# Attention loop of a fused block: TensorE takes the key steps four at a time, and eight slots hold exponentials

### What is the reference?

```python
# x: (2, 1024, 128); 16 heads of 8
x = x + gated_recurrence(layernorm(x))
x = x + experts(layernorm(x))
x = x + attention(layernorm(x))
x = x + experts(layernorm(x))

def attention(x):
    Q, K, V = x @ Wq.T + bq, x @ Wk.T + bk, x @ Wv.T + bv     # split into 16 heads of 8
    Q, K = rope(Q, K)
    scores = einsum("bhqd,bhkd->bhqk", Q, K) / sqrt(8)
    attn = softmax(scores, axis=-1)
    return heads_joined(einsum("bhqk,bhkd->bhqd", attn, V)) @ Wo.T + bo
```

### Which lines change?

The slots for exponentials go from 4 to 8 (two more tiles, free at that time, are used), and the loop of TensorE goes over four steps at a time: four pairs of scores with two units of maxima between them, then the values of four steps. The transposition of a pass's maxima (`max_turn`) moves from behind the values of steps 0 and 1 to between the second and the third pair of scores of the pass's first group. On ScalarE the copy of the last pass's sums (`sums_out`) moves from behind the first exponential of a pass to behind the fourth, after `neg_max`. The two PSUM banks of the scores, and `scores(s)` waiting for exponential s-2, stay.

```diff
-        PR = [... for t in (X3S, PRD)]
+        PR = [... for t in (X3S, PRD, XM, Y)]
...
-        SLOTS = 4
+        SLOTS, BATCH = 8, 4
...
         def exponentials(s):
-            return PR[s // 2 % 2][:, s % 2 * PH:(s % 2 + 1) * PH, :]
+            return PR[s // 2 % (SLOTS // 2)][:, s % 2 * PH:(s % 2 + 1) * PH, :]
...
             for s in range(STEPS):
                 exps(act, s)
-                if s % TB == 0 and s:
-                    sums_out(act, s // TB - 1)
                 if s % TB == TURN_AT + 2 and s // TB + 1 < PASSES:
                     neg_max(act, s // TB + 1)
+                if s % TB == TURN_AT + 2 and s >= TB:
+                    sums_out(act, s // TB - 1)
...
-            for s in range(2):
+            for s in range(BATCH):
                 scores(pe, s)
-            for s in range(0, STEPS, 2):
-                if s + 2 < STEPS:
-                    scores(pe, s + 2)
-                for u in units_of(s):
-                    max_unit(pe, u)
-                if s + 3 < STEPS:
-                    scores(pe, s + 3)
-                if sums_turned_at(s) is not None:
-                    sums_turn(pe, sums_turned_at(s))
-                values(pe, s)
-                values(pe, s + 1)
-                if s % TB + 1 == TURN_AT and s // TB + 1 < PASSES:
-                    max_turn(pe, s // TB + 1)
+            for s in range(0, STEPS, BATCH):
+                for i in range(BATCH):
+                    if s % TB == 0 and i == 2 and s // TB + 1 < PASSES:
+                        max_turn(pe, s // TB + 1)
+                    if s + BATCH + i < STEPS:
+                        scores(pe, s + BATCH + i)
+                    for u in units_of(s + i):
+                        max_unit(pe, u)
+                    if sums_turned_at(s + i) is not None:
+                        sums_turn(pe, sums_turned_at(s + i))
+                for i in range(BATCH):
+                    values(pe, s + i)
```

More of the change, by code:

```diff
@@ L136, in program @@
         VS = [VSA[:, t, :, :] for t in range(TB // 2)] + [VSB[:, t, :, :] for t in range(TB // 2)]
-        PR = [t[:, :, :].rearrange("p a c -> p (a c)").rearrange("p (h q) -> p h q", h=HG) for t in (X3S, PRD)]
+        PR = [t[:, :, :].rearrange("p a c -> p (a c)").rearrange("p (h q) -> p h q", h=HG) for t in (X3S, PRD, XM, Y)]
         MR = sb("MR", [P, 2, PH * OT])
```

### What does the profiler show before the change?

The page is one execution under the profiler, slowest core; times in us unless marked ns, Lnnn a source line. Parts: engine busy times, 40 slices in busy tenths (PEclk is TensorE's granted clock), DMA queues, the critical chain, the costliest instruction groups (busy, mean ns, idle before and its releaser), DMA issues.

```text
span 270.2 us, 4536 instructions; the slowest of 8 cores (262.9 to 270.2 us)
## 1 busy us (share of the span) xinstructions
PE 226.0 (84%) x1632; PEld 159.8 (59%) x1632; DVE 183.7 (68%) x393; ACT 123.2 (46%) x247; POOL 77.3 (29%) x72
## 2 busy tenths in 40 slices
PE   0779868754999869999899599299899999999993
PEld 0767647743865334665368599064455555589772
DVE  4976698898647954559978871188677773055784
ACT  1626515530355343434564133007677777723561
POOL 0682433793004551117556225000000000000032
PEclk9999997995599975999999799869999999999998
DMA  6876000000000000000000085786000000000000
GB/s 157 138 228 230 2 0 0 1 2 5 0 0 1 2 0 1 0 0 0 2 1 1 2 191 137 194 223 131 3 3 0 3 3 1 2 2 1 2 0 19
DMA packets 10883, 11.43 MB, mean 42 GB/s; under 512 B 957, under 2 KB 9069, under 8 KB 10861
## 3 DMA queue, kind: packets, MB, share of 16 engines
q1 hardware_dynamic: 9806, 10.68, 15.9%
q10 hardware_dynamic: 1056, 0.47, 0.7%
HBM read 8.06 MB, written 3.08 MB: 41 GB/s over the span
## 4 chain that ended last, share of the span: by engine, by line
PE 57%; DVE 24%; issue 7%; DMA 6%; ACT 3%; POOL 1%; SPq 1%; ACTq 0%; DVEq 0%
PE BKP L317 7%; PE BK L1033 6%; PE BK L1014 5%; PE BKP L321 5%; PE BKP L977 4%; DVE BMV L256 4%; PE BKP L323 3%; PE BKP L322 3%; PE BK L680 3%; PE BK L597 3%; PE BKP L680 2%; DMA QH<-q_parts 2%; ACT X3S L1022 2%; PE BK L321 2%; PE BK L322 2%
## 5 line engine op out<-in xcount | busy, mean ns | idle before, releaser
L986 DVE TENSOR_REDUCE MR<-BKP 128x1 f32<-128x1024 f32 x32 | 38.8, 1224 | 22.8 <-PE BKP L977 22.8
L714 POOL TENSOR_TENSOR Y<-Y,PRD 128x512 f32<-128x512 f32 (+1 forms) x17 | 19.3, 1135 | 111.3 <-DVE PRD L700 111.0
L317 PE MATMUL BKP<-CONST 128*128 128x128 f32 x252 | 39.1, 316 | 8.2 <-DMA CONST<-in_const 8.2
L317 PEld LDWEIGHTS BKP<-CONST 128*128 128x128 f32 x252 | 36.6, 227 | 9.3 <-DMA CONST<-in_const 8.2
L625 ACT ACTIVATE WSPLIT<-XM 128x512 fp32r<-128x512 f32 (+1 forms) x24 | 13.5, 561 | 30.0 <-DVE XM L618 18.0
L1014 PE MATMUL BK<-QH,SCR 128*128 128x256 bf16 x128 | 24.1, 275 | 3.0 <-ACT X3S L1022 1.6
L977 PE MATMUL BKP<-SCR,QH 128*128 128x512 bf16 x64 | 20.9, 414 | 5.8 <-DMA QH<-q_parts 5.2
L1022 ACT ACTIVATE X3S<-BK 128x512 f32<-128x512 f32 x32 | 18.8, 597 | 6.5 <-PE BK L1014 6.2
L618 DVE TENSOR_TENSOR XM<-BK,XF 128x512 f32<-128x512 f32 (+1 forms) x24 | 14.4, 598 | 9.3 <-PE BK L597 9.0
L633 POOL TENSOR_TENSOR WSPLIT<-XM,WSPLIT 128x512 fp32r<-128x512 f32 x8 | 10.4, 1296 | 33.7 <-ACT WSPLIT L625 33.7
L1022 ACT ACTIVATE PRD<-BK 128x512 f32<-128x512 f32 x32 | 18.9, 600 | 2.2 <-PE BK L1014 1.8
(11 more groups left out here) (263 smaller groups left out, 508.6 us busy)
## 6 DMA issues: line engine op xcount, KB each, us to landing
k_parts<-PRT SPq DMA_DIRECT2D x4, 288.0 KB, 4.4
k_parts<-PRT SPq DMA_DIRECT2D x2, 576.0 KB, 6.2
SCR<-k_parts SPq DMA_DIRECT2D x4, 288.0 KB
SCR<-k_parts SPq DMA_DIRECT2D x2, 576.0 KB
X<-in_x SPq DMA_DIRECT2D x2, 256.0 KB, 4.8
COS<-in_cos SPq DMA_DIRECT2D x1, 512.0 KB, 6.1
SIN<-in_sin SPq DMA_DIRECT2D x1, 512.0 KB, 6.2
WA<-in_w_a ACTq DMA_DIRECT2D x1, 448.0 KB, 6.5
```

Source lines behind the costliest of these rows:

```text
L317: nc.tensor.matmul(bank[:, 0:D], IDENT, IDENT, start=True, stop=True)
L714: nc.gpsimd.tensor_tensor(Y[:, j % 2, 0:w], Y[:, j % 2, 0:w], PRD[:, e % 2, 0:w], ALU.add).then_inc(S["y"], 1)
L986: nc.vector.tensor_reduce(MR[:, r % 2, u % UNITS:u % UNITS + 1], MXB[u % 2][:, :, :], AX.XY, ALU.max).then_inc(S["mr"], 1)
```

### How fast was the old version?

| | before |
|---|---|
| median of 3 runs (lowest to highest) | 269.52 us (268.63 to 270.78) |
| the profiled execution: time, span of its slowest core | 272.26 us, 270.2 us |
| spans of the 8 cores | 262.9 to 270.2 us |
| TensorE busy, whole span | 226.0 us (84%) |
| ScalarE busy, whole span | 123.2 us (46%) |
| 190 to 220 us of the span: TensorE / ScalarE / VectorE busy | 29.33 / 22.52 / 22.46 of 30 us, granted clock 1.00 |
| one exponential of 128x512 (L1022) | 597 to 600 ns, 64 of them |
| one maximum of 128x1024 (L986) | 1224 ns, 32 of them |
| start of a pair of scores to start of the unit of maxima behind it | 208.26 to 208.49 us |
| start of that unit to start of the next pair of scores | 208.49 to 208.93 us |
| start of that pair to start of the values | 208.93 to 209.24 us |
| start of the values of two steps to start of the next scores | 209.24 to 209.81 us |

### What happened to the run time?

New time over old: 1.0226, so slower.

The change made the kernel slower: 276.23 us in the median of four executions (lowest 274.79), beside 270.15 us for the kernel before, also of four. The ratio is 1.0226, 95% interval 1.0138 to 1.0314: that it is slower is clear, that it is by more than 2% is not. The profiled execution took 276.74 us; the spans of its cores are 268.2 to 274.7 us. In some executions (one of the four behind each of these medians, and more of them in the experiments) the cores of one die ran at a lower clock and took longer; ratios and readings of traces leave such executions and cores out, medians do not.

What follows compares the result with a forecast made beforehand. TensorE was taken to bound the loop; passes of about 8.1 us instead of 6.6 add 7.5 us in five, the first 1.2, the last two 1.7: +10.4, 279.9 us. Forecast 279.5 us, range 275.5 to 283.5.

Steps and rivals of the forecast that it cites:

- That it ends slower, near 279.5 us: Whole kernel: forecast 279.5 us, range 275.5 to 283.5; slower by over 1% given a chance of 0.94.
- That the change-overs saved between scores and values are given back by the two banks: A pass's second group of four: third pair of scores not before 1.08 us, so 3.2 us instead of 3.1.
- That the late turn delays the fifth exponential and so the third pair of scores: A pass's first group: fifth exponential at 1.67 to 2.27 us, third pair at 2.32, values end at 4.43.
- That the row of maxima lands too late for the next pass: First group's end: row leaves at 1.58 us, lands 3.3 later at 4.9, while the next scores need it at 4.43.
- That the first pass adds 1.2 us: Start of the loop: the first pass was to add some 1.2 us of the forecast +10.4.
- That the last two passes add 1.7 us together: End of the loop, without units of maxima, ScalarE setting the pace: some 1.7 us more together.
- The strongest way to the other side: In the loop: deeper slots let TensorE catch up, only change-overs and copy count, 266 us; faster by over 1%: 0.02.
- the copy's 0.35 us per pass: In each pass: a gain of 0.35 us from the copy of the sums, counted in the 266 us case.

### Why was the prediction right on the outcome and too high on the size?

The main cause of the slowdown is the place that the new order gives the turned maxima. They are transposed between the second and the third pair of scores of a pass's first group of four; ScalarE takes its instructions in order and must take them, and the copied sums, ahead of its fifth exponential; and the third pair of scores is to go into the PSUM bank which that exponential empties. ScalarE idled 1.50 us for the turn and TensorE 0.99 us for the bank, in each pass. With the turn alone put at the head of the group, groups of four and two banks unchanged, a pass went from 7.20 to 6.52 us (6.60 in the kernel before), the loop from 58.4 to 53.6 us (52.5), and the whole kernel from 1.0226 (1.0138 to 1.0314) to 1.0056 (0.9972 to 1.014) times the kernel before. That is 4.8 of the 5.9 us that the loop had grown. The other 1.1 us are the last two passes, without units of maxima, where four pairs of scores in a row wait for two banks: with the turn at the head of the group TensorE still waited 0.68, 0.25 and 0.47 us for them there. Taken by twos, with the turn left late, the stretch from the last turn to the last copy of the sums went from 10.05 to 8.77 us; the whole kernel took 275.11 us, a difference from 276.23 that the intervals of the two don't separate.

Point by point:

- **That it ends slower, near 279.5 us.** Forecast was 279.5 with a range of 275.5 to 283.5; measured 276.23, inside the range near its low end. The direction held; the growth was 6 us, not 10.
- **That the change-overs saved between scores and values are given back by the two banks.** Nearly, and the wait was as forecast: the third pair of scores comes 1.08 us into the second group (197.24 to 198.32), put at 1.08. The second group of four of a pass takes 3.06 us, against 3.10 for two groups of two. The forecast had 3.20, for it took the values of four steps as twice those of two (1.15 us); done in a row they take 1.01 us up to the next scores (199.29 to 200.30).
- **That the late turn delays the fifth exponential and so the third pair of scores.** Right in mechanism, a little high in size: the third pair was put at 2.32 us into the group and came at 2.15 (193.10 to 195.25); the group was put at 4.43 us and took 4.14. The pass grew by 0.6 us and not by the whole 0.99 us wait, since 0.3 us came back with the moved copy of the sums, which before had held up a pair of scores (204.76 to 205.72, 0.96 us instead of 0.66), and 0.08 us with the change-overs. The moved copy was not tried alone.
- **That the row of maxima lands too late for the next pass.** This step failed. It was to add 0.47 us to every pass, from a landing 3.3 us after the maxima were negated. That figure was read in the first pass, where the DMA engines were 0.76 to 0.86 busy. In the passes after it (DMA share 0.00 to 0.04) the row landed 1.57 to 1.61 us after its issue on all cores (on core 5 issued at 194.59, last update of its semaphore at 196.16), 1.1 us ahead of the scores that need it (197.24), and no such wait is in the trace. Where scores did wait for the row, in the first passes, they started some 0.05 us behind that update. A pass grew by 0.6 us instead of 1.5: 0.47 of the 0.9 too much is this row, the other 0.43 the two groups, put at 4.43 and 3.2 us and measured at 4.14 and 3.06. The five passes grew by 2.6 us instead of 7.5, as the last of them, which ends in a pass without units of maxima, grew by only 0.17.
- **That the first pass adds 1.2 us.** It added 2.2, and the trace shows two things that the forecast did not have. On four cores TensorE waited up to 2.47 us for the second row of maxima (before, up to 1.21); on the other four the granted clock fell to 0.50 behind waits (2.2 and 0.47 us on core 5) and stayed there for most of the pass. The stretch shrinks with the order, though waits for that row and falls of the clock are still in those traces: with the first pass by twos the stretch took 10.41 us in the mean, with the turn at the head of the group 10.19, against 12.40 with the change and 12.24 when its first pass was run again in a kernel that differs only behind it. How the 2.2 us split between the transfer and the clock was not separated. The Trainium skill, "TensorE: Matmul & The Clock Gate", section "HAM oscillation — how this bites in real kernels", tells of matmuls that go on at the lower clock after a wait for a DMA. The trace of core 5 agrees: its scores had waited 2.2 us for the row (to 181.15 us), and 0.50 was granted from 184 to 190 us.
- **That the last two passes add 1.7 us together.** Right in kind, too high in size: from the last turn to the last copy of the sums it took 10.05 us instead of 8.93, 1.1 more; and with the turn at the head of the group the whole loop, too, stayed 1.1 us longer than before.
- **The strongest way to the other side**, that deeper slots let TensorE catch up within the group, so that the change-overs and the moved copy alone would count: they do not. Eight slots alone left the pass at 6.60 us. Of the gains it counted, the copy's 0.35 us per pass came as 0.3. What is short is not a place for the exponentials but the turned maxima, on time.

The idle 0.99 us of TensorE in each pass look like memory that has run out. The Trainium skill, "Perfetto Trace Analysis", section "Optimization Strategy", says that the same gap, repeated, can mean too little SBUF or PSUM. With the same slots and the same banks the pass lost 0.68 us when the turn moved, so here the gap was mostly the order of work; only at the end of the loop were the two banks short without it.

One more reading: in the kernel before with the turn alone made late, a pass took 6.94 us instead of 6.60. That is 0.34 us, half of the 0.68 that the late turn costs in the groups of four. In the loop by twos the values of two steps stand between the turn and the next use of the bank, and TensorE waits only 0.26 us.

### What carries over to other kernels?

When a loop is regrouped, find the small operations that another engine must take in order (here a transpose of 0.27 us that ScalarE waits for) and place each so that its user gets it before it runs dry; here its price was its lateness, one for one (0.22 us earlier, 0.22 us off the pass), once nothing stood between it and the producer's next need of the same bank. More slots help only the side that waits for slots: look in the trace for a wait that names one before adding them. And take a latency from the stretch in which the sum needs it: a landing of 3.3 us, read beside heavy transfers, was 1.6 us in the quiet passes.

### What did the runs show of the hardware?

- Values of four steps in a row are closer together: the second block of 16 small matmuls starts 0.46 us after the first (199.29 to 199.75 in the changed kernel), where a block of 16 followed by scores takes 0.57 us (209.24 to 209.81 before).
- The copy of the sums (128x128) starts 0.18 us after the negated maxima and the next exponential 0.15 us after the copy, though each is shown as 0.25 to 0.27 us long: these small instructions overlap on ScalarE.
- In these traces a fall of the clock lasted longer in the loop with more waits. From 180 to 190 us of the span the core with the lowest mean granted clock had 0.83 before and 0.50 after. Before, core 0 too had waited 2.9 us for its first row of maxima and fallen to 0.50 (182 to 184 us), but it was back at 0.90 in the two us behind that.
- The third to seventh rows of negated maxima (1 KB each, from SBUF to SBUF), sent while the DMA engines were nearly idle, landed 1.57 to 1.63 us after their issue before and after the change. The second row, sent beside the transfers of the first pass, took 1.85 to 3.82 us before and 2.03 to 4.99 us after.
